# Graph network layer, first batch: x from the ScalarE queue in halves, the operator copied by VectorE, the low parts of W1 all on VectorE

### Which function is being tuned?

```python
def hypergraph_conv(x, adj, W, b):
    H = (adj != 0).astype(x.dtype)
    w = adj.reshape(N, -1)[:, :C]
    Dn = jnp.einsum('nce,ne->nc', H, w)          # then 1/Dn where Dn > 0
    Be = H.sum(axis=1)                           # then 1/Be where Be > 0
    m = Be[:, :, None] * jnp.einsum('nce,nch->neh', H, jnp.einsum('ncd,hd->nch', x, W))
    return Dn[:, :, None] * jnp.einsum('nce,neh->nch', H, m) + b

h = jax.nn.relu(hypergraph_conv(x, adj, W1, b1))      # 512 -> 1024
h = layer_norm(h, gamma, beta)
y = hypergraph_conv(h, adj, W2, b2) + x               # 1024 -> 512
out = _layernorm(x + y, axis=-1)
```

### What does the change do?

Only the work of the first batch is touched, apart from the count of `w_ready`, which now goes up twice a batch. x of batch 0 is issued by ScalarE's queue, in two halves of the features, each with its own semaphore, and no longer by SyncE between the adjacency and W1. VectorE makes the mask, edge weights and edge scales of each half of the graphs as that half lands, copies the operator out of PSUM, and makes all four low parts of W1; GpSimd makes none. On ScalarE, the order of the W1 and aggregate splits changes, and the four `add_gamma` of VectorE come after all of them.

```diff
@@ sync
             load_adj(0)
-            load_x(0)
             for i in range(W1_LOADS):
@@ tensor
             def operator(b):
-                pe.wait_ge(w_ready, b + 1)
                 for half, ready in enumerate((beht_first_ready, beht_last_ready)):
+                    pe.wait_ge(w_ready, 2 * b + half + 1)
                     pe.wait_ge(ready, b + 1)
...
             def aggregate_x(b, dt):
-                if dt == 0:
-                    pe.wait_ge(x_loaded[b % 2], 16 * (b // 2 + 1))
+                if b == 0 and dt % 2 == 0:
+                    pe.wait_ge(first_x_loaded[dt // 2], 16)
+                elif dt == 0:
+                    pe.wait_ge(x_loaded[b % 2], x_landed(b))
@@ scalar
+            for i, ready in enumerate(first_x_loaded):
+                cols = slice(i * DI // 2, (i + 1) * DI // 2)
+                act.dma_start(x_ring[0][:, :, cols], x_v[0, :, :, cols]).then_inc(ready, 16)
             act.wait_ge(ones_ready, 1)
             act.activation(ones_r[:], ones[:], ACT.Copy).then_inc(ones_r_ready, 1)
             scale_edges(0)
             split_w1(0)
-            copy_gt(0)
-            split_w1(1)
             split_at(0, 0)
             split_at(0, 1)
+            split_w1(1)
+            split_at(0, 2)
             split_w1(2)
-            split_at(0, 2)
+            split_at(0, 3)
             split_w1(3)
             act.wait_ge(consts_loaded, 48)
             split_w2(0)
-            split_at(0, 3)
             split_w2(1)
             split_w2(2)
             scale_by_beta(0)
@@ vector
+            def first_edge_scales():
+                for half, graphs in enumerate(halves):
+                    dve.wait_ge(adj_loaded[half], 16)
+                    dve.tensor_scalar(ht_sb[:, graphs], adjt_sb[:, graphs], 0.0, None, ALU.not_equal)\
+                       .then_inc(ht_ready, 1)
+                    dve.tensor_copy(beht_w[:, graphs, P], adjt_sb[:, graphs, 0]).then_inc(w_ready, 1)
+                    dve.wait_ge(ht_ready, half + 1)
+                    dve.tensor_reduce(deg[:, graphs], ht_sb[:, graphs], AX.X, ALU.add).then_inc(be_steps, 1)
+                    dve.wait_ge(be_steps, 3 * half + 1)
+                    dve.tensor_scalar(degs[:, graphs], deg[:, graphs], 1.0, None, ALU.max).then_inc(be_steps, 1)
+                    dve.wait_ge(be_steps, 3 * half + 2)
+                    dve.reciprocal(be[:, graphs], degs[:, graphs]).then_inc(be_steps, 1)
+                    if half == 0:
+                        dve.wait_ge(be_steps, 3)
+                        for g in range(HALF):
+                            last = dve.tensor_scalar(beht_w[:, g, :P], ht_sb[:, g], be[:, g:g + 1], None, ALU.mult)
+                        last.then_inc(beht_first_ready, 1)
...
+            def copy_first_gt():
+                for half in range(2):
+                    dve.wait_ge(gt_done, half + 1)
+                    dve.tensor_copy(gt[:, halves[half]], gt_halves[half]).then_inc(gt_ready, 1)
...
-            edge_scales(0)
+            first_edge_scales()
             scale_operator(0)
+            copy_first_gt()
+            split_w1(0)
             split_at(0, 0)
             split_at(0, 1)
             split_w1(1)
             split_at(0, 2)
+            split_w1(2)
+            split_at(0, 3)
+            split_w1(3)
             dve.wait_ge(consts_loaded, 48)
-            add_gamma(0)
-            split_w1(3)
-            split_at(0, 3)
-            for ht in range(1, HT // 2):
+            for ht in range(HT // 2):
                 add_gamma(ht)
@@ gpsimd
-            for i in (0, 2):
-                cols = slice(i * W1_TILES * P, (i + 1) * W1_TILES * P)
-                pool.wait_ge(w1h_ready[i], 1)
-                pool.tensor_tensor(w1l[:, :, cols], w1_stage[i], w1h[:, :, cols].bitcast(F32), ALU.subtract)\
-                    .then_inc(w1l_ready[i], 1)
             pool.wait_ge(consts_ready, 1)
```

More of the change, by code:

```diff
@@ L154, in adj_resnorm_kernel @@
         x_loaded = [sem(f"x_loaded{i}") for i in range(2)]
+        first_x_loaded = [sem(f"first_x_loaded{i}") for i in range(2)]
         adj_loaded = [sem(f"adj_loaded{i}") for i in range(2)]
@@ L208, in pieces, with x_landed @@
             return found
+        def x_landed(b):
+            return 16 * (b // 2 + b % 2)
         def batches(body):
@@ L221, in load_adj @@
                     sp.wait_ge(ht_ready, 2 * b)
-                    sp.wait_ge(w_ready, b)
+                    sp.wait_ge(w_ready, 2 * b)
                 for half, graphs in enumerate(halves):
@@ L621, in edge_scales @@
                        .then_inc(ht_ready, 1)
-                dve.tensor_copy(beht_w[:, :, P], adjt_sb[:, :, 0]).then_inc(w_ready, 1)
+                    dve.tensor_copy(beht_w[:, graphs, P], adjt_sb[:, graphs, 0]).then_inc(w_ready, 1)
                 for half, graphs in enumerate(halves):
@@ L695, in residual @@
                         dve.wait_ge(w1l_ready[i], 1)
-                dve.wait_ge(x_loaded[b % 2], 16 * (b // 2 + 1))
+                if b == 0:
+                    dve.wait_ge(first_x_loaded[0], 16)
+                    dve.wait_ge(first_x_loaded[1], 16)
+                else:
+                    dve.wait_ge(x_loaded[b % 2], x_landed(b))
                 dve.scalar_tensor_tensor(resid[:, g], x_ring[b % 2][:, g], 2.0, b2b[:], ALU.mult, ALU.add)\
```

### Where does the old version spend its time?

One profiled execution on the slowest core, in us unless ns is written; L12 is line 12 of the kernel. 1 busy time (PEld: TensorE's weight loads), 2 busy tenths in 40 slices (PEclk: granted clock), 3 DMA queues, 4 the chain that ended last, 5 costly groups with the idle time before them and its releaser, 6 DMA issues.

```text
span 248.3 us, 3876 instructions; the slowest of 8 cores (244.7 to 248.3 us)
## 1 busy us (share of the span) xinstructions
PE 224.5 (90%) x1065; PEld 183.5 (74%) x1065; DVE 191.1 (77%) x365; ACT 114.0 (46%) x188; POOL 93.4 (38%) x87
## 2 busy tenths in 40 slices
PE   7559998949699999999999999997999999979991
PEld 7458886638488888867888888885888888858880
DVE  3516999999899859997666569995965467985982
ACT  2157995952132578650121587730213688600221
POOL 1034253996011246663101337851010359511023
PEclk9959999999999999999999999999999999999997
DMA  3995601600000000835000003100000004000012
GB/s 52 269 318 147 191 1 42 160 12 0 1 1 3 0 0 2 262 121 167 2 3 0 1 3 132 39 0 0 3 1 0 3 0 169 0 0 4 1 71 99
DMA packets 10213, 14.15 MB, mean 57 GB/s; under 512 B 848, under 2 KB 4944, under 8 KB 10192
## 3 DMA queue, kind: packets, MB, share of 16 engines
q1 hardware_dynamic: 10192, 13.91, 18.6%
HBM read 9.71 MB, written 4.19 MB: 56 GB/s over the span
## 4 chain that ended last, share of the span: by engine, by line
PE 50%; DVE 23%; issue 16%; DMA 4%; ACT 3%; POOL 1%; SPq 1%; DVEq 0%; POOLq 0%; ACTq 0%
PE p_main L443 8%; PE p_main L444 8%; PE p_main L445 8%; DVE rl L814 6%; PE p_at L309 5%; PE p_main L317 5%; PE p_main L318 5%; PE p_main L322 5%; DVE sums L705 4%; DMA t_sb<-w1t 4%; DVE w2l L671 2%; ACT rr L537 2%; DVE blocks L719 1%; PE p_agg L401 1%; PE p_agg L404 1%
## 5 line engine op out<-in xcount | busy, mean ns | idle before, releaser
L317 PE MATMUL p_main<-ath,w1h 128*128 128x512 f32 x128 | 51.5, 402 | 1.0 <-ACT rr L537 1.0
L443 PE MATMUL p_main<-w2h,rh 128*128 128x512 f32 x120 | 48.7, 406 | 3.1 <-DVE rl L814 2.5
L942 POOL TENSOR_TENSOR sums<-sums,rq 128x512 f32<-128x512 f32 x24 | 43.0, 1790 | 22.5 <-ACT rq L541 21.9
L318 PE MATMUL p_main<-ath,w1l 128*128 128x512 f32 x128 | 50.7, 396 | 0.0
L322 PE MATMUL p_main<-atl,w1h 128*128 128x512 f32 x128 | 49.9, 395 | 0.0
L445 PE MATMUL p_main<-w2h,rl 128*128 128x512 f32 x120 | 47.3, 395 | 0.0
L444 PE MATMUL p_main<-w2l,rh 128*128 128x512 f32 x120 | 47.3, 394 | 0.0
L814 DVE TENSOR_TENSOR rl<-rr,rh 128x512 fp32r<-128x512 f32 x32 | 29.8, 932 | 12.5 <-ACT rr L537 12.5
L913 POOL TENSOR_TENSOR small<-small,neghalf 128x1 f32<-128x1 f32 x16 | 11.6, 728 | 65.3 <-DVE small L786 65.3
L443 PEld LDWEIGHTS p_main<-w2h,rh 128*128 128x128 f32 x120 | 22.6, 188 | 9.1 <-issue 4.4
L317 PEld LDWEIGHTS p_main<-ath,w1h 128*128 128x128 f32 x128 | 24.4, 190 | 6.6 <-issue 1.2
(11 more groups left out here) (116 smaller groups left out, 340.1 us busy)
## 6 DMA issues: line engine op xcount, KB each, us to landing
x_sb<-x SPq DMA_DIRECT2D x4, 1024.0 KB, 7.5
out<-t_sb SPq DMA_DIRECT2D x3, 1024.0 KB, 4.4
adjt_sb<-adjt SPq DMA_DIRECT2D x8, 128.0 KB, 4.5
t_sb<-w1t SPq DMA_DIRECT2D x2, 512.0 KB, 11.3
resid<-w1t SPq DMA_DIRECT2D x2, 512.0 KB, 12.6
x_sb<-w2t SPq DMA_DIRECT2D x1, 1024.0 KB, 9.4
t_sb<-w2t SPq DMA_DIRECT2D x1, 1024.0 KB, 7.5
out<-t_sb SPq DMA_DIRECT2D x4, 256.0 KB, 2.0
```

What stands on the lines that cost most here:

```text
L317: pe.matmul(p_main[ht % MAIN][:], w1h[:, dt, cols], ath[:, dt], start=dt == 0, stop=False)
L318: pe.matmul(p_main[ht % MAIN][:], w1l[:, dt, cols], ath[:, dt], start=False, stop=False)
L443: pe.matmul(acc, rh[:, ht, rows], w2h[:, ht, piece.cols], start=ht == 0, stop=False)
L942: pool.tensor_tensor(sums[:, 1], sums[:, 1], rq[:, ht % RS], ALU.add).then_inc(sumsq_steps, 1)
```

### How long did it take before?

| what | value |
|---|---|
| time, median of 3 runs | 249.37 us (249.31 to 249.89) |
| profiled execution, first to last instruction on the slowest core (the only time that it has) | 248.3 us |
| spans of the 8 cores | 244.7 to 248.3 us |
| PE busy | 224.5 us (90%) |
| DVE busy | 191.1 us (77%) |
| ACT busy | 114.0 us (46%) |
| POOL busy | 93.4 us (38%) |
| chain that ended last, by engine | PE 50%, DVE 23%, issue 16%, DMA 4%, ACT 3% |

### What happened to the run time?

Slower: a run takes 1.0% more time than it did.

The changed kernel takes 251.91 us (median of 4 runs, 251.85 to 253.23) against 249.50 us for the kernel before in the same measurement: a ratio of 1.0102 with a 95% interval of 1.0075 to 1.0128. It is about 1% slower.

What follows compares the result with a forecast made beforehand. The prediction took ScalarE's in-order queue, waiting for W1 before copying the operator, to bound the first batch's start. It summed 1.1 us and 0.7 us from earlier W2 to 1.8 us gained, forecasting 247.6 us, range 245.9 to 249.1 us.

Steps and rivals of the forecast that it cites:

- VectorE copies the operator around 11.5 us, the hidden tiles come 4 to 5 us earlier: Start of first batch: VectorE's copy right after TensorE's transpose ends ScalarE's wait for W1; most of the gain lost before the end.
- A second queue fills DMA time that lies idle, and W2 lands 0.7 us earlier: First 5 us, DMA engines only 0.27 busy: x starting about 1 us earlier fills part, an estimated 0.7 us gained.
- W2 at 22.5 us bounds the first ReLU: ScalarE before the first ReLU: five 0.71 us steps after W2 leave it free at 26.1 instead of 26.92 us, 0.9 us gained.
- the 1 to 1.5 us of the prediction: VectorE at the first hidden tiles: gamma sums end near 26 us, so it follows ScalarE and gains 1 to 1.5 us.
- VectorE's two more subtractions of W1 fall where it was idle: VectorE before the first rl: the time of two added W1 subtractions is lost only in idle time.
- TensorE may run at the lower clock after the third hidden tile: TensorE in the first batch: waits after the third hidden tile, may run slower for a while; its slack should absorb that.
- The gain holds to the end: After the first batch's start: VectorE, then TensorE, run on without slack, so the 1.8 us should hold to the end.
- The other side that was named: First batch loads: x competes with W1 and adjacency, W2 lands 2 us later, ReLUs 1 us later, 250.4 us; slower had 0.11.

### Why was the prediction wrong?

The main cause: moving x of the first batch to ScalarE's queue makes the adjacency land late (a median of 7.5 us after its issue in place of 3.5 us on the slowest cores), and the whole first batch waits for the operator that is made from it. That move alone, put into the kernel before, costs 1.14% (252.02 us, ratio 1.0114, interval 1.0067 to 1.0161); the whole change costs 1.02% (251.91 us); the change with x left on SyncE's queue costs nothing that can be measured (249.21 us, ratio 1.0018, interval 0.9987 to 1.0048). Within one execution of the changed kernel, the four cores that used the first half of the adjacency by 4.7 us have spans of 246.8 to 247.6 us, the four that used it at 6.5 to 7.6 us spans of 249.9 to 250.4 us. Below, the aggregation is the first product of x with the operator, and the first `rl` is VectorE's low part of the first hidden tile.

- **VectorE copies the operator around 11.5 us, the hidden tiles come 4 to 5 us earlier.** This step failed. It took the adjacency's arrival of before, used in halves at 4.36 and 5.45 us, for granted. With x beside it, the two loads took a median of 7.5 us in place of 3.5 us; their halves were used at 7.41 and 10.35 us on the slowest core, VectorE copied the operator at 17.42 us, and the aggregation started at 17.99 us instead of 15.04 us. With x back on SyncE's queue it started at 11.45 us in the mean of the cores, against 14.13 us before: once the adjacency was on time the earlier copy gained 2.7 us there, and 2.5 us at the first hidden product (14.51 against 17.04 us), short of the 4 to 5 us.
- **A second queue fills DMA time that lies idle, and W2 lands 0.7 us earlier.** The engines were busier in the first 5 us (a share of 0.41 against 0.27), but W2 was there at about 22.1 us against 22.5 us, some 0.4 us earlier, and the adjacency paid for it. The 0.7 us was an estimate from the idle share; no run shows it. A low mean share of the DMA engines was read as room; it did not tell how two loads would share them. The Trainium skill, "DMA: Bandwidth & Descriptors", section "Issuing engines are not separate DMA queues", says that loads issued from different engines end up on the same 16 DMA engines and interleave there; the section "Queues, rings and completion order" has each of them take turns between the queues that hold work. The traces agree in that the adjacency took 3.5 us to landing with x behind it in the same queue and 7.5 us with x on the other queue; the turns themselves are not seen in them. Holding x back on ScalarE's queue until the adjacency had landed shows the like between x and W1: the adjacency was on time, W1's first part was split at 8.47 us instead of 13.57 us, x kept TensorE waiting until 15.05 us, and the kernel took 252.68 us.
- **W2 at 22.5 us bounds the first ReLU.** The bound was real but out of reach: in the changed kernel ScalarE came to W2 at 26.6 us. With x on SyncE's queue ScalarE did wait 0.41 us for W2, until 22.17 us, on the slowest core (four of the eight cores waited for it; in the kernel before, four had too, though not the slowest), and the first `rl` came 1.27 us earlier than before in the mean, near the 1 to 1.5 us of the prediction.
- **VectorE's two more subtractions of W1 fall where it was idle.** This term was put at nothing, and failed with the adjacency late. Between the last low part of the aggregate and the first `rl`, 3.2 us passed on VectorE before (25.68 to 28.92 us); after the change it is 5.2 us (26.54 to 31.74 us), with the last of W1's low parts and all four gamma sums in it. On the slowest core, the aggregation to the first `rl` took 13.75 us against 13.88 us, although its first 16 products had become 1.73 us faster; with x alone moved, so with the old order of work, and equally fast products, it took 12.05 us. With the new order and x held back until the adjacency had landed, the aggregation started as in the kernel before (15.05 against 15.04 us), with products as slow, and the first `rl` came 1.84 us later. Of the 1.7 us between 13.75 and 12.05 us, 1.2 us come back: from the first `rl` to the row sums at the end of the first batch's hidden tiles, the changed kernel took 36.18 us, the one with x alone moved 37.39 us.
- **TensorE may run at the lower clock after the third hidden tile.** It waited there only 0.41 us. TensorE was slow earlier, between the late operators: the filler, 14 products there to keep it busy, took 3.20 us instead of 1.73 us. The profile has a clock of 1.00 there; with x alone moved the same filler took the same 3.20 us at a recorded 0.50. The aggregation after it gained: 2.02 us, at a granted clock of 1.00 (2.4 GHz), where it had taken 3.75 us at 0.50 (1.2 GHz) after 3.93 us of idleness. Leaving the filler out moved the aggregation ahead by 1.46 us and made its first 16 products 1.73 us longer; the kernel took 252.15 us.
- **The gain holds to the end.** The loss did: 2.6 us at the first `rl` in the mean of the cores, 2.2 us at the row sums of the first batch, 2.4 us in the time. The gain that appears with x on SyncE's queue did not: 1.27 us at the first `rl`, 0.44 us at the row sums, nothing that can be told in the time. Between those two points the cores took 37.1 to 37.7 us in place of 36.2 to 36.7 us. On the slowest cores VectorE was busy 36.69 of 37.73 us there, and 36.08 of 36.72 us before: it had hardly any slack, as predicted, but its own work took 0.6 us longer. Why it did was not isolated.
- **The other side that was named**, x competing with W1 and the adjacency, was the right contest with the wrong victim: it was priced by W2 coming 2 us later (250.4 us), while W2 came no later and the adjacency, at the head of the chain, did.

### What carries over to other kernels?

In this kernel, a load moved to a second queue was not only started earlier (1.05 against 2.06 us), it also made a load land later that had been ahead of it (7.5 against 3.5 us): one queue in the order of need had acted as a priority, and two queues gave it up. Before such a move, ask which load heads the chain, and what else will be in flight beside it. And a wait that is removed is worth only what the next ones allow: with x left on SyncE's queue and so the adjacency on time, the aggregation started 2.7 us earlier in the mean, 1.3 us of it were left at the first `rl`, and none could be told in the time.

### What did the runs show of the hardware?

The delay of the adjacency is not the same on all cores: in one execution of the changed kernel the first half was used at 4.0 to 4.7 us on four cores and at 6.5 to 7.6 us on the other four, with the same program. The time is that of the slowest core, so it takes the worse of the two. Why the cores differ was not found.

The recorded clock seems to miss slow stretches. In the changed kernel without the filler products ahead of the transposes, the first 16 aggregation products, from 16.53 us on, took 3.75 us on the slowest core, 421 ns each in the median, and the window (PE, PEld, DVE, ACT, POOL busy, granted clock, DMA share, GB/s) shows the full clock:

```profile
15.00:20.00 5.00, 4.77 (x21) 4.08 (x21) 2.90 (x7) 0.60 (x1) 0.00 (x0) 1.00 0.89 250
```

In the changed kernel with x held back until the adjacency had landed, the same 16 took the same 3.75 us and 421 ns with the lower level on record:

```profile
16.00:18.00 2.00, 2.00 (x12) 2.00 (x11) 0.00 (x0) 0.60 (x1) 0.00 (x0) 0.50 1.05 274
```

At full speed the same 16 took 2.02 us in the changed kernel. The duration of an instruction of known shape is then the better witness; that the clock was low in the first case is a reading of these equal times.
